# Scan stage: turned states copied two tiles at a time, relu of the step size on VectorE, step-size projections three beats apart

## The chip, the cores and the metric

One core of one Trainium2 chip runs the program. Its engines are TensorE (PE; its weight loads are rows of their own, PEld), VectorE (DVE), ScalarE (ACT), GpSimd (POOL) and SyncE (SP), which issues the DMA transfers. The metric is the device time of one execution in microseconds.

## What is computed

The program is a stack of layers over 2 x 2048 tokens of width 256: a butterfly feed-forward layer, a Mamba layer, the feed-forward layer again, a mixture of experts, sparse attention, and the experts again. The change lies in the Mamba layer:

```python
x_dbl = u @ x_proj_w.T
dt = rmsnorm(x_dbl[..., :R], dt_ln_w)
Bm = rmsnorm(x_dbl[..., R:R + N], b_ln_w)
Cm = rmsnorm(x_dbl[..., R + N:], c_ln_w)
dt = jax.nn.softplus(dt @ dt_proj_w.T + dt_proj_b)
A = -jnp.exp(A_log)
dA = jnp.exp(dt[..., None] * A)
dBu = (dt * u)[..., None] * Bm[:, :, None, :]
def step(h, inp):
    dA_t, dBu_t = inp
    h = dA_t * h + dBu_t
    return (h, h)
y = jnp.einsum('lbin,bln->bli', h_seq, Cm)
y = y + u * D
y = y * jax.nn.silu(gate)
return y @ out_proj_w.T
```

There are 512 inner channels (I), 16 states to each (N), and R is 64.

## The kernel before

`mamba_block` takes the 4096 tokens in 8 blocks of 512 (BLK). The channels are 4 groups k of 128 partitions. A *beat* is one scan: one state of one group over 512 tokens. A block has 4 groups x 16 states = 64 beats (BEATS), the whole stage 512. Four beats with the same group are a unit (QS = 4). Beat t in this text is counted within its block, and beat 68 is beat 4 of the next one.

The engines' orders are written by one loop over t (TIMES), in which each engine has a lag of its own against the scan:

- ScalarE makes the decay factor dA of beat t + 2 (`make_dA`, line 993) into one of three PSUM tiles `dA_ps`. It waits until the scan three beats before has freed the tile.
- GpSimd makes dBu for two beats at once (line 933), into five buffers, so at most about ten beats ahead.
- VectorE scans (line 1094) from `dA_ps` and `dBu` into `h`, a unit's four states into one of three buffers.
- TensorE turns the states with the identity (`turn_h`, line 1191): at odd t the tiles t - 5 and t - 4, four transposes each, into `hT_ps`. Two PSUM buffers of 128x512 are used in turn, so a tile waits until the copy two tiles back is done.
- ScalarE copies each turned tile to SBUF (`take_hT`, line 1006), at even t: tile t - 6, the dA, tile t - 5. Four SBUF buffers.
- TensorE multiplies the tiles by C (`times_C`, line 1203) at even t, tiles t - 8 and t - 7, into `yT_ps`.

The work of the next block and the last one is spread over the beats by a table of slots (SLOT): the convolution's 4 x 4 taps (line 1145, into `A_ps`), silu with its two table loads (lines 960 to 962), `x_proj` (1155), the norm, the turn of its result (1163), the four step-size projections `dt_proj` (1168, at beats 40, 42, 44, 46) into the one PSUM tile `B_ps`, `soften` one beat after each, Exp and Ln over 128x2048 (980, 985, beats 48 and 49), GpSimd's `make_dt`, the turn of y (1214), the skip and gate on VectorE (1099, 1105), and the output matmuls (1178), four pieces for each of two pairs, the second pair at beats 47 to 50, with its addition on VectorE (1111) at beat 52. Softplus is made as relu(z) + ln(1 + exp(-|z|)): `soften` is two ScalarE passes over the same PSUM tile, Abs (973) and Relu (975), and the next projection waits until both have read it.

Every engine works through its instructions in this order, and semaphores make one wait for another. SyncE issues the DMAs of a block in one queue: store of the last output (line 881), behind it the loads of B for the next block's quarters 1 to 3 (`Bq`, line 872), the residual input (877), the gate (854).

## Time and profile before

| what | value |
|---|---|
| median of 3 runs | 3295.17 us (3292.82 to 3295.32) |
| profiled execution | 3293.37 us |
| its span, first to last instruction | 3291.6 us |
| mean granted TensorE clock | 0.908 of full speed |
| scans of the Mamba stage | 490.7 to 1288 us of the span |
| busy, whole span | PE 81%, PEld 66%, DVE 58%, ACT 52%, POOL 42% |

Times in the rows are in us from the start of the span, unless marked ns. A row of a timeline has its start, how long its group lasts, the engine and the line, and in square brackets how long the engine had been idle before it and what it is thought to have waited for. A start minus the start before is what an instruction holds of its engine; it can be less than the duration, since the end of one overlaps the next. An fp32 matmul with a moving operand appears as two rows (x2 for one).

### The profile page before, as it was taken

Reading aid. Unit: us, or ns where it says so; the run is one execution under the profiler, and the core shown is the slowest. Engines: PE = TensorE matmul, PEld = TensorE weight load, DVE = VectorE, ACT = ScalarE, POOL = GpSimd, SP = SyncE. Lnnn points to the kernel's source line nnn. Section 1 sums busy time; section 2 is a strip of 40 time slices with the busy share of each in tenths; the row PEclk is TensorE's granted clock in tenths of the full one; section 3 lists DMA queues with packets and bytes.
Section 4 is the critical chain, followed back from the end, with each engine's and each line's share of the span. In section 5 each row is a group of like instructions: output and inputs, shape, how many; then the busy total and the mean of one; then the engine's idle time right before and its main releaser. Section 6 shows DMA issues by size and latency. Waiting matters only on the chain. (4 is left out here: it accounts for less than half of the span.)

```text
span 3291.6 us, 54380 instructions
## 1 busy us (share of the span) xinstructions
PE 2659.4 (81%) x20561; PEld 2182.1 (66%) x20624; DVE 1921.7 (58%) x3154; ACT 1724.4 (52%) x3178; POOL 1366.4 (42%) x744
## 2 busy tenths in 40 slices
PE   1797957888888886998499996748888887399993
PEld 1687825665666665797389995536666666389992
DVE  7653218888888897654533334636666665533334
ACT  1542428888998896542154542226555562254540
POOL 6110019889888895111267761000000001276750
PEclk7898978999999999997599998779999996599996
DMA  6112742233323331115323224765555556223316
GB/s 247 65 46 64 212 93 58 64 91 79 74 58 68 78 79 59 39 33 193 101 86 102 86 62 133 259 165 112 110 113 113 108 99 206 83 81 105 100 49 212
DMA packets 280768, 344.02 MB, mean 105 GB/s; under 512 B 29939, under 2 KB 222325, under 8 KB 277844
## 3 DMA queue, kind: packets, MB, share of 16 engines
q1 hardware_dynamic: 262484, 297.59, 33.8%
q0 software_dynamic: 12288, 31.60, 3.0%
...
## 5 line engine op out<-in xcount | busy, mean ns | idle before, releaser
L933 POOL TENSOR_TENSOR mam_dBu<-mam_Bq,mam_dtu 128x1024 f32<-128x1024 f32 x256 | 603.0, 2387 | 36.2 <-DVE mam_h L1094 20.5
L1094 DVE TENSOR_TENSOR_SCAN mam_h<-mam_dA_ps,mam_h_last,mam_dBu 128x512 f32<-128x512 f32 x384 | 466.1, 1266 | 63.1 <-ACT mam_dA_ps L993 42.6
L1191 PE MATMUL mam_hT_ps<-g_ident,mam_h 128*128 128x128 f32 x2048 | 330.7, 297 | 73.2 <-ACT mam_hT L1006 70.2
L1191 PEld LDWEIGHTS mam_hT_ps<-g_ident,mam_h 128*128 128x128 f32 x2048 | 272.4, 196 | 163.0 <-ACT mam_hT L1006 116.9
L993 ACT ACTIVATE mam_dA_ps<-mam_dt,g_neg_A 128x512 f32<-128x512 f32 x512 | 364.8, 713 | 19.1 <-DVE mam_h L1094 17.8
L1713 ACT ACTIVATE expert_hid_high<-expert_h_ps,expert_b 128x512 fp32r<-128x512 f32 x256 | 176.1, 688 | 352.0 <-PE expert_h_ps L98 325.4
L1006 ACT COPY mam_hT<-mam_hT_ps 128x512 f32<-128x512 f32 x512 | 307.5, 601 | 62.5 <-PE mam_hT_ps L1191 62.0
L102 DVE TENSOR_TENSOR expert_hid_low<-expert_h_ps,expert_hid_high 128x512 fp32r<-128x512 f32 x256 | 177.1, 692 | 231.8 <-ACT expert_h_ps L1713 231.8
L1339 POOL TENSOR_TENSOR route_rstd<-route_mv,g_minus_half 128x4 f32<-128x4 f32 x16 | 19.4, 1214 | 678.0 <-DVE route_mv L1355 678.0
L2269 ACT ACTIVATE att_probs<-att_S_ps,att_shift 128x256 f32<-128x256 f32 x512 | 200.6, 475 | 190.9 <-DVE att_shift L2177 187.4
L96 PE MATMUL expert_y_ps<-expert_w_high,expert_hid_high 128*128 128x256 f32 x1024 | 285.9, 279 | 0.0
L97 PE MATMUL expert_y_ps<-expert_w_high,expert_hid_low 128*128 128x256 f32 x1024 | 283.5, 277 | 0.0
L98 PE MATMUL expert_y_ps<-expert_w_low,expert_hid_high 128*128 128x256 f32 x1024 | 283.3, 277 | 0.0
L1632 POOL DMA_INDIRECT done<-expert_y,g_send x128 | 127.5, 996 | 217.5 <-DVE expert_y L1746 203.2
L96 PE MATMUL expert_h_ps<-expert_xT_high,expert_w_high 128*128 128x512 f32 x512 | 201.9, 394 | 7.4 <-DVE expert_xT_low L102 7.4
L98 PE MATMUL expert_h_ps<-expert_xT_low,expert_w_high 128*128 128x512 f32 x512 | 203.4, 397 | 0.0
L97 PE MATMUL expert_h_ps<-expert_xT_high,expert_w_low 128*128 128x512 f32 x512 | 202.7, 396 | 0.0
L2173 DVE TENSOR_REDUCE att_top_w<-att_S_ps 128x4 f32<-128x1024 f32 x128 | 156.8, 1225 | 75.7 <-PE att_S_ps L2344 75.2
L1622 POOL DMA_INDIRECT expert_x<-rows,g_fetch x128 | 131.8, 1030 | 163.2 <-issue 95.9
L1746 DVE TENSOR_TENSOR expert_y<-expert_y_ps,expert_b 128x256 f32<-128x256 f32 x128 | 54.5, 426 | 239.9 <-PE expert_y_ps L98 239.9
L97 PEld LDWEIGHTS expert_y_ps<-expert_w_high,expert_hid_low 128*128 128x128 f32 x1024 | 192.6, 188 | 0.1
L98 PEld LDWEIGHTS expert_y_ps<-expert_w_low,expert_hid_high 128*128 128x128 f32 x1024 | 192.5, 188 | 0.0
...
## 6 DMA issues: line engine op xcount, KB each, us to landing
...
att_Kw<-k_parts SPq DMA_DIRECT2D x128, 256.0 KB, 4.9
...
att_qz<-q_parts SPq DMA_DIRECT2D x128, 128.0 KB, 5.5
...
```

Source lines behind the costliest of these rows:

```text
L96: nc.tensor.matmul(out, lhs[0], rhs[0], start=start, stop=False)
L97: nc.tensor.matmul(out, lhs[1], rhs[0], start=False, stop=False)
L98: return nc.tensor.matmul(out, lhs[0], rhs[1], start=False, stop=stop)
L102: return engine.tensor_tensor(low, x, high.bitcast(F32), ALU.subtract)
L933: nc.gpsimd.tensor_tensor(dBu[b // 2 % NB][:], Bq[q][:, m:m + 2, :], dtu[:, k:k + 1, :].to_broadcast([P, 2, BLK]), ALU.mult)\
L993: nc.scalar.activation(dA_ps[b % NA][:], dt[c % 2][:, k, :], ACT.Exp, scale=g["neg_A"][:, k, st:st + 1]).then_inc(s["dA_ready"], 1)
L1006: nc.scalar.copy(hT[e % NT_][:], hT_ps[e % NP][:]).then_inc(s["hT_taken"], 1)
L1094: nc.vector.tensor_tensor_scan(h[U % NH][:, m, :], dA_ps[b % NA][:], dBu[b // 2 % NB][:, m % 2, :], first, ALU.mult, ALU.add).then_inc(s[" ...
L1191: t = nc.tensor.transpose(hT_ps[e % NP][:, j * P:(j + 1) * P], flat[:, tile * QS + j::NTB], g["ident"][:])
L1713: nc.scalar.activation(h, h_ps[n % NHP][:], ACT.Relu, bias=b1[e % 2][:, m:m + 1], scale=1.0)\
L2173: nc.vector.tensor_reduce(top_w[:, h], S_ps[gr % 2][:], AX.X, ALU.max).then_inc(s["tops"], 1)
L2269: nc.scalar.activation(probs[gr][:, h, :], S_ps[gr % 2][:, h, :], ACT.Exp, bias=shift[:, hh:hh + 1], scale=0.25).then_inc(s["exp_done"], 1)
```

## The change

Three things, all in `mamba_block`.

The turned states are handled in pairs. `hT_ps` is one tile of two PSUM banks in place of two tiles, `hT` is two tiles of 128x1024 in place of four of 128x512, and ScalarE takes both tiles with one copy of 128x1024, ahead of the two dA. TensorE's eight transposes wait for the copy of the pair before, and the products with C wait for the copy of the whole pair.

The relu of `soften` moves from ScalarE to VectorE: `tensor_scalar` with add and max, out of the same PSUM tile, one beat after the Abs pass. It waits for the Abs pass, and frees `B_ps`.

The slots: `dt_proj` at 40, 43, 46, 49; `soften` at 41, 44, 47, 50; `relu` at 42, 45, 48, 51; Exp and Ln at 52 and 53; the second pair of output matmuls at 51 to 54 (`out` 179), its addition at 56 (`take_out` 184).

```diff
-        NB, NH, NT_, NA, NP = 5, 3, 4, 3, 2
+        NB, NH, NT_, NA = 5, 3, 2, 3
...
-        hT = [r.sb(f"hT{b}", [P, BLK]) for b in range(NT_)]
+        hT = [r.sb(f"hT{b}", [P, 2, BLK]) for b in range(NT_)]
...
-        hT_ps = [r.ps(f"hT_ps{i}", [P, BLK]) for i in range(NP)]
+        hT_ps = r.ps("hT_ps", [P, 2, BLK])
...
-                    mean=29, pow=36, scale=36, turn=37, xdT=39, dt_proj=(40, 42, 44, 46), soften=(41, 43, 45, 47),
-                    soft_exp=48, soft_log=49, make_dt=(60, 76, 92, 108), make_CB=68,
+                    mean=29, pow=36, scale=36, turn=37, xdT=39, dt_proj=(40, 43, 46, 49), soften=(41, 44, 47, 50),
+                    relu=(42, 45, 48, 51), soft_exp=52, soft_log=53, make_dt=(60, 76, 92, 108), make_CB=68,
...
-                    finish=(91, 107, 123, 139), out=(141, 175), take_out=(146, 180))
+                    finish=(91, 107, 123, 139), out=(141, 179), take_out=(146, 184))
...
-                wait(act, "dtu_ready", IB * (n - 2) + k + 1)
                 nc.scalar.activation(soft[:, k, :], B_ps[:], ACT.Abs, bias=b_dt[:, k:k + 1], scale=1.0)\
                     .then_inc(s["softened"], 1)
-                nc.scalar.activation(dt[n % 2][:, k, :], B_ps[:], ACT.Relu, bias=b_dt[:, k:k + 1], scale=1.0)\
-                    .then_inc(s["B_taken"], 1)
...
-            def take_hT(e):
-                act.wait_ge(s["hT_full"], e + 1)
-                wait(act, "C_done", e + 1 - NT_)
-                nc.scalar.copy(hT[e % NT_][:], hT_ps[e % NP][:]).then_inc(s["hT_taken"], 1)
+            def take_hT(pair):
+                act.wait_ge(s["hT_full"], 2 * pair + 2)
+                wait(act, "C_done", 2 * (pair + 1 - NT_))
+                nc.scalar.copy(hT[pair % NT_][:], hT_ps[:]).then_inc(s["hT_taken"], 1)
...
+            def relu(n, k):
+                dve.wait_ge(s["softened"], IB * n + k + 1)
+                wait(dve, "dtu_ready", IB * (n - 2) + k + 1)
+                nc.vector.tensor_scalar(dt[n % 2][:, k, :], B_ps[:], b_dt[:, k:k + 1], 0.0, ALU.add, ALU.max)\
+                    .then_inc(s["B_taken"], 1)
...
-                wait(pe, "hT_taken", e + 1 - NP)
+                if e % 2 == 0:
+                    wait(pe, "hT_taken", e // 2)
...
-                pe.wait_ge(s["hT_taken"], e + 1)
+                pe.wait_ge(s["hT_taken"], e // 2 + 1)
```

ScalarE around the last Abs pass, Exp and Ln. First the kernel before; `mam_dA_ps` is the decay factor, `mam_hT` the turned state in SBUF, `mam_soft` the buffer of the softplus, `mam_h_last` the state kept for the next block:

```order
ACTIVATE mam_soft<-mam_B_ps,mam_b_dt 128x512
ACTIVATE mam_dt1<-mam_B_ps,mam_b_dt 128x512
COPY mam_hT2<-mam_hT_ps0 128x512
ACTIVATE mam_dA_ps2<-mam_dt0,g_neg_A 128x512
COPY mam_hT3<-mam_hT_ps1 128x512
COPY mam_h_last<-mam_h2 128x4
ACTIVATE mam_soft<-mam_soft 128x2048
ACTIVATE mam_dA_ps0<-mam_dt0,g_neg_A 128x512
ACTIVATE mam_soft<-mam_soft 128x2048
COPY mam_hT0<-mam_hT_ps0 128x512
```

The same place on ScalarE in the changed kernel:

```order
ACTIVATE mam_soft<-mam_B_ps,mam_b_dt 128x512
ACTIVATE mam_dA_ps0<-mam_dt1,g_neg_A 128x512
COPY mam_hT1<-mam_hT_ps 128x1024
ACTIVATE mam_dA_ps1<-mam_dt1,g_neg_A 128x512
COPY mam_h_last<-mam_h1 128x4
ACTIVATE mam_soft<-mam_soft 128x2048
ACTIVATE mam_dA_ps2<-mam_dt1,g_neg_A 128x512
ACTIVATE mam_soft<-mam_soft 128x2048
COPY mam_hT0<-mam_hT_ps 128x1024
```

The pass into `mam_dt` is gone from ScalarE, one copy stands where two stood with a dA between them, and Exp comes two beats after the last Abs pass, where it came one beat after.

TensorE from the last step-size projection (`mam_xdT,mam_w_dt`) on, before; the convolution is `mam_hs,mam_diag`, the output matmuls `mam_w_out`, the turn `g_ident,mam_h`, the product with C `mam_yT_ps`:

```order
MATMUL mam_B_ps<-mam_xdT,mam_w_dt 128x512
MATMUL mam_hT_ps0<-g_ident,mam_h2 128x128 x4
MATMUL mam_hT_ps1<-g_ident,mam_h2 128x128 x4
MATMUL mam_B_ps<-mam_w_out,mam_gate0 128x256 x2
MATMUL mam_yT_ps<-mam_hT0,mam_CB1 32x128 x4
MATMUL mam_yT_ps<-mam_hT1,mam_CB1 32x128 x4
MATMUL mam_B_ps<-mam_w_out,mam_gate0 128x256 x2
MATMUL mam_hT_ps0<-g_ident,mam_h0 128x128 x4
MATMUL mam_hT_ps1<-g_ident,mam_h0 128x128 x4
MATMUL mam_B_ps<-mam_w_out,mam_gate0 128x256 x2
```

The same in the changed kernel:

```order
MATMUL mam_B_ps<-mam_xdT,mam_w_dt 128x512
MATMUL mam_yT_ps<-mam_hT1,mam_CB1 32x128 x8
MATMUL mam_A_ps<-mam_hs,mam_diag 128x512
MATMUL mam_hT_ps<-g_ident,mam_h0 128x128 x8
MATMUL mam_A_ps<-mam_hs,mam_diag 128x512
MATMUL mam_B_ps<-mam_w_out,mam_gate0 128x256 x2
MATMUL mam_yT_ps<-mam_hT0,mam_CB1 32x128 x8
MATMUL mam_A_ps<-mam_hs,mam_diag 128x512
MATMUL mam_B_ps<-mam_w_out,mam_gate0 128x256 x2
MATMUL mam_hT_ps<-g_ident,mam_h1 128x128 x8
```

The last projection stands at beat 49, just ahead of the convolution's taps, and three of the four output pieces now stand beside a tap.

## Rows read from the trace of the kernel before

**Rows 1.** Busy time by stretch, 700 to 800 us: from:to, length, each engine's busy (instructions)

```profile
700.00:800.00 100.00, 87.73 (x872) 61.95 (x871) 85.76 (x84) 89.19 (x163) 86.54 (x41) 0.98 0.31 72
```

**Rows 2.** Groups by line: count, busy us, mean ns, idle us before, releasers

```profile
L1094 DVE TENSOR_TENSOR_SCAN mam_h<-mam_dA_ps,mam_h_last,mam_dBu 128x512 f32<-128x512 f32 x384 | 466.1, 1266 | 63.1 <-ACT mam_dA_ps L993 42.6 <-POOL mam_dBu L933 20.0 <-issue 0.2
...
L1006 ACT COPY mam_hT<-mam_hT_ps 128x512 f32<-128x512 f32 x512 | 307.5, 601 | 62.5 <-PE mam_hT_ps L1191 62.0
```

**Rows 3.** Timeline of VectorE, one block; the scans ahead of which it idled

```profile
775.32 1.28 DVE L1094 TENSOR_TENSOR_SCAN mam_h<-mam_dA_ps,mam_h_last,mam_dBu 128x512 f32<-128x512 f32 x1 [1.71 <-POOL mam_dBu L933]
...
778.20 1.28 DVE L1094 TENSOR_TENSOR_SCAN mam_h<-mam_dA_ps,mam_h_last,mam_dBu 128x512 f32<-128x512 f32 x1 [1.60 <-ACT mam_dA_ps L993]
...
785.33 1.28 DVE L1094 TENSOR_TENSOR_SCAN mam_h<-mam_dA_ps,mam_h_last,mam_dBu 128x512 f32<-128x512 f32 x1 [0.41 <-ACT mam_dA_ps L993]
...
786.92 1.28 DVE L1094 TENSOR_TENSOR_SCAN mam_h<-mam_dA_ps,mam_h_last,mam_dBu 128x512 f32<-128x512 f32 x1 [0.31 <-ACT mam_dA_ps L993]
...
798.78 3.67 DVE L1094 TENSOR_TENSOR_SCAN mam_h<-mam_dA_ps,mam_h_last,mam_dBu 128x512 f32<-128x512 f32 x3 [1.07 <-ACT mam_dA_ps L993]
...
822.97 1.28 DVE L1094 TENSOR_TENSOR_SCAN mam_h<-mam_dA_ps,mam_h_last,mam_dBu 128x512 f32<-128x512 f32 x1 [1.06 <-ACT mam_dA_ps L993]
...
825.57 0.69 DVE L1111 TENSOR_TENSOR mam_xr<-mam_B_ps,mam_xr 128x512 f32<-128x512 f32 x1 [1.32 <-PE mam_B_ps L1178]
...
830.35 7.16 DVE L1094 TENSOR_TENSOR_SCAN mam_h<-mam_dA_ps,mam_h_last,mam_dBu 128x512 f32<-128x512 f32 x6 [2.90 <-POOL mam_dBu L933]
...
839.04 1.28 DVE L1094 TENSOR_TENSOR_SCAN mam_h<-mam_dA_ps,mam_h_last,mam_dBu 128x512 f32<-128x512 f32 x1 [1.54 <-ACT mam_dA_ps L993]
...
867.76 2.46 DVE L1094 TENSOR_TENSOR_SCAN mam_h<-mam_dA_ps,mam_h_last,mam_dBu 128x512 f32<-128x512 f32 x2 [0.19 <-ACT mam_dA_ps L993]
...
871.09 2.46 DVE L1094 TENSOR_TENSOR_SCAN mam_h<-mam_dA_ps,mam_h_last,mam_dBu 128x512 f32<-128x512 f32 x2 [0.87 <-ACT mam_dA_ps L993]
...
874.44 1.28 DVE L1094 TENSOR_TENSOR_SCAN mam_h<-mam_dA_ps,mam_h_last,mam_dBu 128x512 f32<-128x512 f32 x1 [0.90 <-ACT mam_dA_ps L993]
```

**Rows 4.** Timeline of ScalarE around the silu

```profile
821.69 0.58 ACT L1006 COPY mam_hT<-mam_hT_ps 128x512 f32<-128x512 f32 x1 [2.58 <-PE mam_hT_ps L1191]
...
822.17 0.70 ACT L993 ACTIVATE mam_dA_ps<-mam_dt,g_neg_A 128x512 f32<-128x512 f32 x1
...
822.80 0.59 ACT L1006 COPY mam_hT<-mam_hT_ps 128x512 f32<-128x512 f32 x1
...
824.57 1.28 ACT L960 ACT_TABLE_LOAD   x1
...
829.57 0.70 ACT L993 ACTIVATE mam_dA_ps<-mam_dt,g_neg_A 128x512 f32<-128x512 f32 x1
```

**Rows 5.** Groups of ScalarE by line and shape, columns as in rows 2

```profile
L975 ACT ACTIVATE mam_dt<-mam_B_ps,mam_b_dt 128x512 f32<-128x512 f32 x32 | 22.6, 706 | 0.0
...
L2286 ACT COPY att_PTs<-att_T_ps 128x512 f32<-128x512 f32 x32 | 18.7, 586 | 26.2 <-PE att_T_ps L2385 26.2
...
L2291 ACT COPY att_OT<-att_T_ps 128x256 f32<-128x256 f32 x32 | 11.9, 372 | 23.5 <-PE att_T_ps L2408 23.5
```

**Rows 6.** Timeline of TensorE, beat 79

```profile
821.05 1.06 PE L1191 MATMUL mam_hT_ps<-g_ident,mam_h 128*128 128x128 f32 x8
821.94 1.02 PE L1145 MATMUL mam_A_ps<-mam_hs,mam_diag 128*128 128x512 f32 x2
822.80 1.03 PE L1178 MATMUL mam_B_ps<-mam_w_out,mam_gate 128*128 128x256 f32 x4
```

**Rows 7.** Groups of VectorE by line and shape, columns as in rows 2

```profile
L2192 DVE COPY att_PT<-att_T_ps 128x512 f32<-128x512 f32 x128 | 87.8, 686 | 5.0 <-PE att_T_ps L2363 4.3
...
L1360 DVE TENSOR_SCALAR route_x<-route_x,route_mv,route_rstd 128x256 f32<-128x256 f32 x64 | 22.0, 407 | 0.0
```

**Rows 8.** Timelines of SyncE and GpSimd, the loads of Bq

```profile
780.51 4.71 SPq L872 DMA_DIRECT2D mam_Bq<-bc_T  x3
...
791.80 4.69 POOL L933 TENSOR_TENSOR mam_dBu<-mam_Bq,mam_dtu 128x1024 f32<-128x1024 f32 x2 [2.30 <-DMA mam_Bq<-bc_T]
```

More of the change, by code:

```diff
@@ L1017, in _ @@
                 if t % 2 == 0 and 0 <= t - EVAC_LAG < ALL:
-                    take_hT(t - EVAC_LAG)
+                    take_hT((t - EVAC_LAG) // 2)
                 if 0 <= t + AHEAD < ALL:
                     make_dA(t + AHEAD)
-                if t % 2 == 0 and 0 <= t - EVAC_LAG < ALL:
-                    take_hT(t - EVAC_LAG + 1)
                 if t % QS == 0 and 0 < t <= ALL:
@@ L1122, in _ @@
                 for k in range(IB):
+                    n = due(t, SLOT["relu"][k])
+                    if n is not None:
+                        relu(n, k)
                     n = due(t, SLOT["skip"][k])
@@ L1187, in turn_h @@
                     pe.wait_ge(s["scanned"], QS * (U + 1))
-                wait(pe, "hT_taken", e + 1 - NP)
+                if e % 2 == 0:
+                    wait(pe, "hT_taken", e // 2)
                 flat = h[U % NH][:].rearrange("p m t -> p (m t)")
                 for j in range(QS):
-                    t = nc.tensor.transpose(hT_ps[e % NP][:, j * P:(j + 1) * P], flat[:, tile * QS + j::NTB], g["ident"][:])
+                    t = nc.tensor.transpose(hT_ps[:, e % 2, j * P:(j + 1) * P], flat[:, tile * QS + j::NTB], g["ident"][:])
                 t.then_inc(s["hT_full"], 1)
```

2 lines of the change are left out of this document (1 added, 1 removed).

## The prediction, made before the changed kernel was run

> **What bounds the kernel now.** The change touches one stage, the scan of `mamba_block`, so I read the busy time by stretch first. Between 700 and 800 us all four compute engines are busy 86 to 89% [rows 1]: nobody is idle for long, and no single engine is the bound. The groups of instructions say whom the clockwork hangs on. VectorE's scans take 1.27 us each and it waits 63.1 us before the 384 of the one form, mostly for the decay factors that ScalarE makes (dA) [rows 2]. ScalarE's hT copies waited 62.5 us, nearly all for TensorE's transposes [rows 2]. So ScalarE, in program order, passes TensorE's delays on to VectorE.
>
> Then VectorE's own timeline over one block of 64 beats, from the scan at 775.32 us (beat 51, counted back from the skip addition of beat 58) to the same scan one block later, 102.0 us on [rows 3]. Its gaps are the map of the stage: 1.71 and 1.60 (ScalarE runs Exp and Ln over 128x2048), 0.41, 0.31, 1.07, 1.06 (transposes late behind convolution and output matmuls), 1.32 (output matmuls late), 2.90 (silu), 1.54, and 0.19, 0.87 and 0.90 (ScalarE runs two softplus passes every other beat). That is 13.9 us a block; the rest is VectorE at work, a scan every 1.19 us (7.16 us for six, in the row at 830.35). A scan ahead of a gap shows 1.28 us, so each gap costs 0.09 more than it shows. The 2.90 gap is put down to GpSimd, but the scan starts at 830.35 and the dA started at 829.57 with 0.70 us of run ends at 830.27 [rows 3, 4]: it was ScalarE, back from silu and its two table loads, which began at 824.57.
>
> **Part 1, copies in pairs: what ScalarE saves.** A copy takes 372 ns for 256 columns and 586 ns for 512 [rows 5], so 0.836 ns a column and 158 ns beside; 1024 columns come to 1.01 us. In a row copies start the next instruction 0.48 us after their own start (821.69, 822.17) [rows 4], so one ends under its successor by some 0.11 us. Two copies cost 0.95 us of the engine, one double copy 0.90: 0.05 us saved for each pair, 1.6 us a block. It buys time only where ScalarE is what VectorE waits for, some ten pairs a block: 0.5 us at most. The Trainium skill (Perfetto Trace Analysis, Optimizing Scalar/DVE Operations) states about 51 ns of access overhead for ScalarE on PSUM; the 0.05 agrees.
>
> **Part 2, copies in pairs: what the path pays.** Before, a copy starts when four transposes are done: first transpose 821.05, copy 821.69, dA 822.17, so the dA comes 1.12 us after the turn began [rows 4, 6]. After, all eight must be done, 1.06 us plus some 0.05, and the copy holds ScalarE 0.90: the dA comes 2.0 us after. Where TensorE is early this is free; where ScalarE stands waiting for TensorE the next dA is 0.9 us later. Besides, the two banks are one buffer now: turn, copy, turn is a loop of 1.06 + 0.05 + 1.01 + 0.05 = 2.17 us. Two scans take 2.38, so the loop fits, with 0.2 to spare. I followed the engines through one block, each start being the later of its engine and what it waits for:
> - Beats 60 to 66: convolution taps (about 0.9 us each; 821.94 to 822.80 [rows 6]) stand between the turns. The dA of beat 64 comes 0.5 us late; the 1.07 gap follows as before. +0.5.
> - Beat 82 (the 1.06 gap): dA +0.9, but after one scan VectorE waits 1.32 us for the output matmul anyway. +0.
> - Silu: 0.45 longer until ScalarE enters it and 0.4 more until dA after it; less what the start was late already. +0.7.
> - Beat 90 (the 1.54 gap): TensorE needs both tiles of the previous pair copied before it starts, where it needed one. Its turn starts 1.0 us late, the dA 1.8 late, VectorE 0.6 later than it already is; 0.2 of it goes where it would wait for x_proj. +0.4.
>
> Sum: +1.6 us a block. The other end: if none of the four is absorbed, 4 x 0.9 = 3.6; if each late turn is covered by VectorE's lead, 0. I take 1.6, since the rows at 825.57 and 830.35 decide for each place.
>
> **Part 3, relu to VectorE, dt projections three beats apart, Exp and Ln four later.** ScalarE loses four relus, 706 ns each and 0.58 of the engine with the overlap: 2.3 us. VectorE gains four. No relu from PSUM on VectorE is in the trace. Nearest: a copy of 128x512 out of PSUM at 686 ns, and a two-scalar operation of 128x256 in SBUF at 407 ns, so 0.68 for 512 [rows 7]; less the 0.09 by which scans overlap, 0.60 of the engine. Ends: 0.5 and 0.75; 2.4 us a block, none hidden, because VectorE now leads there. In return the gaps 0.19, 0.87 and 0.90 vanish [rows 3], 2.2 us with their 0.09 each, against three relus of 0.60: -0.4. Through Exp and Ln: ScalarE enters with its lead whole and is held 5.8 us over two beats (a copy 0.90, two dA at 0.63, as from 822.17 to 822.80 [rows 4], and two passes over 2048 columns, by the line of part 1 some 1.8 each), while TensorE has four taps and output pieces at 0.9 besides its turn of 0.89 and the products with C, some 5 us, at the same time. I get gaps of 0.3, 2.1 and 0.8 and 0.2 before the output addition, 3.4 us, and the fourth relu, 4.0; before, 1.71, 1.60, 0.41 and 0.31 with 0.09 each were 4.4: -0.4. Together -0.8 a block.
>
> **Part 4, the load queue.** The second output pair and its addition come four beats later, so SyncE issues the store and behind it the three loads of Bq (780.51 on) four beats later, with the relu some 5.6 us. GpSimd already waits 2.30 us for the first, 11.3 us after its issue, at 791.80 [rows 8]. Now it waits about 8 us. Its product for beat 68 is then done 0.7 (addition) + 0.4 (store) + 11.3 + 2.35 (half of 4.69) = 14.8 us after the addition at beat 56 began. VectorE needs it after 0.7, nine beats (785.33 to 798.78, 13.45) and two scans, 16.5 us. Hidden with 1.7 us left; I count 0.
>
> **Sum.** -0.8 + 1.6 = +0.8 a block, seven transitions, +5.6; prologue and last tile, where copy and relu lie bare, +0.8. The profiled execution took 3293.4 us (span 3291.6 us, and 1.8 around it), so 3299.8; the median of the runs shown is 1.8 above it: **3302 us**.
>
> The same page of the Trainium skill says in that section that grouping into larger operations helps if the engine is saturated, but that where ScalarE is not saturated and causes bubbles on others, breaking up instructions may complete work sooner. The row of 700 to 800 us shows ScalarE 89% busy with bubbles on VectorE, between the two cases; by the first rule rival 1 follows, by the second the pairing alone loses, as in part 2.
>
> **Rivals.**
> 1. *Faster: the smoothing counts, not the latency.* If VectorE's lead covers the late turns (part 2 at 0) and the gaps at Exp and Ln shrink to half of 3.3 us because TensorE's and ScalarE's bursts now coincide, a block gains 0.8 + 1.6 = 2.4, 17 us in all: 3278; for the half of it 3287. For it: VectorE's gap at 825.57 absorbs one place already. Against: dA has three buffers only, so the lead is under two scans. 25%.
> 2. *Slower: the single buffer bites everywhere.* The loop of 2.17 us has 0.2 us to spare against two scans. If handing over costs 0.15 us more at each of its two ends, it is 2.47, and each of some 16 undisturbed pairs a block loses 0.09, and pairs in which ScalarE catches up after a stall (some 8, at 0.95 + 1.26 = 2.2 now) lose 0.27: 3.6 us a block, 29 in all beside the 6: about 3325. It decides from a loop of 2.38 on. 15%.
> 3. *Slower: GpSimd starves.* If Bq lands more than 1.7 us later than I think, VectorE waits for the product of beat 68. Each further us costs one, up to 3 a block: up to 3320. Loads that are issued together with the gate's share the engines. 8%.
> 4. *The change doesn't do what it says:* the dt projections spaced out make no difference since TensorE waits there anyway, everything else cancels: 3295. It is in my own range.
>
> **Chances.** My forecast holds with 52%: 3290 to 3310, the four places each half or double. A measurement of this kernel can tell about 0.2%, 6.6 us. Of the forecast's 52%, 24 lie above 3301.8, 26 within, 2 below; rivals 2 and 3 add 23 to slower; rival 1 gives 22 to faster and 3 to same. Faster 0.24, same 0.29, slower 0.47. The range goes from 3282 to 3319; it leaves out the far part of rivals 1 and 2.
>
> **What would show it.** Copies of 128x1024 at 1.01 us, 256 of them, ScalarE busy some 20 us less over the stage; relu rows on VectorE near 0.69. In VectorE's timeline no gaps between beats 42 and 50, gaps of about 2 us at Exp and Ln, 3.3 or more after silu, about 2.2 at beat 90, and TensorE's wait for the hT copy once a pair, not twice. GpSimd's wait for Bq near 8 us with no VectorE wait behind it; if VectorE waits for dBu at beat 68, part 4 was wrong. Six scans in a row above 7.15 us would mean that the loop is the bound. The block period should go from 102.0 to 102.8 us; below 101 the latency was hidden and rival 1 holds.

## The result, and the profile after

| | before | after |
|---|---|---|
| median of six runs each | 3294.80 us (3292.73 to 3296.14) | 3307.42 us (3304.04 to 3312.38) |
| ratio, 95% interval | | 1.0044 (1.0033 to 1.0054) |
| profiled execution, its span | 3293.37, 3291.6 us | 3304.04, 3302.3 us |
| mean granted TensorE clock | 0.908 | 0.909 |

The changed kernel is 12.6 us slower; 3302 was forecast, with 3282 to 3319, which is 6.8 above the 3295.2 that were known of the kernel before. Busy time by stretch, the row that answers to [rows 1] (same columns):

```profile
700.00:800.00 100.00, 83.98 (x844) 60.98 (x843) 87.60 (x85) 83.44 (x124) 85.24 (x40) 0.95 0.26 66
```

ScalarE is 83% busy, not 89, and VectorE 88%, not 86: work has moved as the diff says, and the stage is longer all the same. The groups that answer to [rows 2, 7], same columns:

```profile
L1089 DVE TENSOR_TENSOR_SCAN mam_h<-mam_dA_ps,mam_h_last,mam_dBu 128x512 f32<-128x512 f32 x384 | 466.5, 1264 | 64.5 <-ACT mam_dA_ps L990 34.0 <-issue 23.0 <-POOL mam_dBu L933 7.0
...
L1089 DVE TENSOR_TENSOR_SCAN mam_h<-mam_dA_ps,mam_dBu 128x512 f32<-128x512 f32 x128 | 149.0, 1208 | 38.4 <-POOL mam_dBu L933 19.2 <-ACT mam_dA_ps L990 13.2 <-issue 5.9
...
L1106 DVE TENSOR_SCALAR mam_dt<-mam_B_ps,mam_b_dt 128x512 f32<-128x512 f32 x32 | 23.5, 733 | 13.4 <-ACT mam_soft L972 13.4
...
L1073 DVE TENSOR_TENSOR mam_CB<-mam_Cf,mam_emask 128x2048 f32<-128x2048 f32 x8 | 25.3, 3161 | 0.0
...
L1003 ACT COPY mam_hT<-mam_hT_ps 128x1024 f32<-128x1024 f32 x256 | 258.6, 1010 | 88.4 <-PE mam_hT_ps L1196 84.8
```

Copies take 1010 ns, 256 of them; the relu takes 733 ns on VectorE. The 384 scans of the first row still wait 64.5 us. The other 128, those of the first block of each sequence, waited 38.4 us, and 55.7 in the kernel before:

```profile
L1094 DVE TENSOR_TENSOR_SCAN mam_h<-mam_dA_ps,mam_dBu 128x512 f32<-128x512 f32 x128 | 149.0, 1211 | 55.7 <-POOL mam_dBu L933 30.9 <-ACT mam_dA_ps L993 20.3 <-issue 4.4
```

So all scans together wait 103 us where they waited 119, and the four relus a block, 23.5 us in all, are more than that. The copies wait 88.4 us, nearly all of it for TensorE, where it was 62.5: ScalarE has 49 us less of copies (258.6 for 307.5) and waits 26 us longer for them.

VectorE's timeline from the output addition of one block (beat 82, the copied `mam_xr`) to that of the next answers to [rows 3]:

```profile
728.10 0.69 DVE L1112 TENSOR_TENSOR mam_xr<-mam_B_ps,mam_xr 128x512 f32<-128x512 f32 x1 [0.44 <-PE mam_B_ps L1182]
...
733.79 2.46 DVE L1089 TENSOR_TENSOR_SCAN mam_h<-mam_dA_ps,mam_h_last,mam_dBu 128x512 f32<-128x512 f32 x2 [3.81 <-issue]
736.88 2.46 DVE L1089 TENSOR_TENSOR_SCAN mam_h<-mam_dA_ps,mam_h_last,mam_dBu 128x512 f32<-128x512 f32 x2 [0.63 <-ACT mam_dA_ps L990]
740.00 2.46 DVE L1089 TENSOR_TENSOR_SCAN mam_h<-mam_dA_ps,mam_h_last,mam_dBu 128x512 f32<-128x512 f32 x2 [0.66 <-issue]
743.91 1.28 DVE L1089 TENSOR_TENSOR_SCAN mam_h<-mam_dA_ps,mam_h_last,mam_dBu 128x512 f32<-128x512 f32 x1 [1.45 <-ACT mam_dA_ps L990]
...
745.75 0.55 DVE L1042 COPY mam_xd<-mam_B_ps 128x384 f32<-128x384 f32 x1
...
786.12 1.28 DVE L1089 TENSOR_TENSOR_SCAN mam_h<-mam_dA_ps,mam_h_last,mam_dBu 128x512 f32<-128x512 f32 x1 [0.63 <-ACT mam_dA_ps L990]
789.42 1.28 DVE L1089 TENSOR_TENSOR_SCAN mam_h<-mam_dA_ps,mam_h_last,mam_dBu 128x512 f32<-128x512 f32 x1 [2.03 <-ACT mam_dA_ps L990]
...
792.98 1.28 DVE L1089 TENSOR_TENSOR_SCAN mam_h<-mam_dA_ps,mam_h_last,mam_dBu 128x512 f32<-128x512 f32 x1 [0.50 <-POOL mam_dBu L933]
...
802.18 2.46 DVE L1089 TENSOR_TENSOR_SCAN mam_h<-mam_dA_ps,mam_h_last,mam_dBu 128x512 f32<-128x512 f32 x2 [0.79 <-issue]
805.58 3.80 DVE L1089 TENSOR_TENSOR_SCAN mam_h<-mam_dA_ps,mam_h_last,mam_dBu 128x512 f32<-128x512 f32 x3 [0.94 <-ACT mam_dA_ps L990]
809.30 3.71 DVE L1073 TENSOR_TENSOR mam_CB<-mam_Cf,mam_emask 128x2048 f32<-128x2048 f32 x1
812.93 7.15 DVE L1089 TENSOR_TENSOR_SCAN mam_h<-mam_dA_ps,mam_h_last,mam_dBu 128x512 f32<-128x512 f32 x6
...
831.50 1.28 DVE L1089 TENSOR_TENSOR_SCAN mam_h<-mam_dA_ps,mam_h_last,mam_dBu 128x512 f32<-128x512 f32 x1 [1.93 <-ACT mam_dA_ps L990]
833.22 0.69 DVE L1112 TENSOR_TENSOR mam_xr<-mam_B_ps,mam_xr 128x512 f32<-128x512 f32 x1 [0.44 <-PE mam_B_ps L1182]
```

The gaps ahead of 786.12, 789.42 and 792.98 are Exp and Ln, the last of them by way of GpSimd, whose step-size work waits 3.42 us for the Ln in this block; there is none at the projections any more, where three stood. After silu the gap is 3.81, and behind it stand 0.63, 0.66 and 1.45 where there was only 1.54.

For the comparison by stretch I use three marks in each block: the output addition, the copy of `x_dbl` (beat 91 or so, 745.75 above) and `make_CB` (beat 68, 809.30). The same marks before, with the last block's skip addition (1290.44):

```profile
723.19 0.69 DVE L1111 TENSOR_TENSOR mam_xr<-mam_B_ps,mam_xr 128x512 f32<-128x512 f32 x1 [1.32 <-PE mam_B_ps L1178]
...
738.80 0.56 DVE L1047 COPY mam_xd<-mam_B_ps 128x384 f32<-128x384 f32 x1
...
802.37 3.00 DVE L1078 TENSOR_TENSOR mam_CB<-mam_Cf,mam_emask 128x2048 f32<-128x2048 f32 x1
...
1290.44 0.76 DVE L1099 SCALAR_TENSOR_TENSOR mam_A_ps<-mam_u,mam_skip,mam_A_ps 128x512 f32<-128x512 f32 x1 [5.43 <-PE mam_A_ps L1214]
```

From the first to the second 15.61 us were needed and are now 17.65; 63.57 and 63.55 from there to `make_CB`; 23.20 and 23.92 to the next addition. As a mean of the six periods that the profile shows whole (620.76 to 1227.06 before, 623.61 to 1240.09 after):

| us a block | addition to `x_dbl` | to `make_CB` | to the next addition | sum |
|---|---|---|---|---|
| before | 15.5 | 63.0 | 22.6 | 101.05 |
| pairs alone (e1) | 17.85 | 64.1 | 22.5 | 104.5 |
| after | 16.8 | 62.75 | 23.2 | 102.75 |
| relu and slots alone (e2) | 15.9 | 61.55 | 22.05 | 99.5 |
| e2, copies in a row, buffer handed over whole (e13) | 15.7 | 62.2 | 22.3 | 100.2 |
| e13, both tiles turned before a copy (e14) | 16.75 | 63.0 | 22.9 | 102.6 |

The forecast had one block, counted at another place, go from 102.0 to 102.8; the mean went up by 1.7.

The last block in the changed kernel:

```profile
1274.35 14.21 DVE L1089 TENSOR_TENSOR_SCAN mam_h<-mam_dA_ps,mam_h_last,mam_dBu 128x512 f32<-128x512 f32 x12 [1.10 <-POOL mam_dBu L933]
...
1308.07 0.76 DVE L1094 SCALAR_TENSOR_TENSOR mam_A_ps<-mam_u,mam_skip,mam_A_ps 128x512 f32<-128x512 f32 x1 [7.11 <-PE mam_A_ps L1219]
```

From the copy of the first `x_dbl` to the first scan the four relus in a row cost 0.2 us (29.66 to 29.85). The 2.3 us before that copy are no part of the change: over the fourteen kernels of this study the copy stood between 461.0 and 465.9, with either form of the relu and of the copies. The last block and its tail took 67.98 us from 1240.09, before 63.38: the last turned states come 1.7 us later (7.11 for 5.43), and VectorE waits for GpSimd at 1274.35, which it did not. In all the stage (first `x_dbl` copy to the first statistics of the next layer, 1310.07 and 1327.37) is 15.0 us longer. The rest of the program, which the change doesn't touch, was 6.6 us shorter in this one execution (1974.9 for 1981.5; over the fourteen profiled executions of this study it lay between 1974.9 and 1983.6).

### The profile page after: what moved, and what is told of

It reads as the page before. It is cut to its first block and busy times, and to the rows that moved or that the text cites. A ratio compares the mean times of both kernels' runs of the same rounds, so it can differ in the third digit from the quotient of the medians.

```text
span 3302.3 us, 53957 instructions
## 1 busy us (share of the span) xinstructions
PE 2633.3 (80%) x20624; PEld 2174.9 (66%) x20624; DVE 1944.6 (59%) x3186; ACT 1699.6 (51%) x2890; POOL 1363.7 (41%) x744
## 3 DMA queue, kind: packets, MB, share of 16 engines
q8 instruction: 162, 2.65, 0.4%
## 5 line engine op out<-in xcount | busy, mean ns | idle before, releaser
L1089 DVE TENSOR_TENSOR_SCAN mam_h<-mam_dA_ps,mam_h_last,mam_dBu 128x512 f32<-128x512 f32 x384 | 466.5, 1264 | 64.5 <-ACT mam_dA_ps L990 34.0
L1196 PE MATMUL mam_hT_ps<-g_ident,mam_h 128*128 128x128 f32 x2048 | 301.7, 293 | 103.6 <-ACT mam_hT L1003 98.3
L990 ACT ACTIVATE mam_dA_ps<-mam_dt,g_neg_A 128x512 f32<-128x512 f32 x512 | 348.3, 693 | 37.1 <-DVE mam_h L1089 33.6
L1003 ACT COPY mam_hT<-mam_hT_ps 128x1024 f32<-128x1024 f32 x256 | 258.6, 1010 | 88.4 <-PE mam_hT_ps L1196 84.8
L1344 POOL TENSOR_TENSOR route_rstd<-route_mv,g_minus_half 128x4 f32<-128x4 f32 x16 | 19.4, 1215 | 674.0 <-DVE route_mv L1360 674.0
```

The lines of the kernel that those rows point to most:

```text
L990: nc.scalar.activation(dA_ps[b % NA][:], dt[c % 2][:, k, :], ACT.Exp, scale=g["neg_A"][:, k, st:st + 1]).then_inc(s["dA_ready"], 1)
L1003: nc.scalar.copy(hT[pair % NT_][:], hT_ps[:]).then_inc(s["hT_taken"], 1)
L1089: nc.vector.tensor_tensor_scan(h[U % NH][:, m, :], dA_ps[b % NA][:], dBu[b // 2 % NB][:, m % 2, :], first, ALU.mult, ALU.add).then_inc(s[" ...
L1196: t = nc.tensor.transpose(hT_ps[:, e % 2, j * P:(j + 1) * P], flat[:, tile * QS + j::NTB], g["ident"][:])
```

## The experiments

The medians of before lay between 3292.8 and 3294.8 us in the comparisons, which were made on different chips: a difference of less than some 3 us between kernels of two comparisons (e1 to e4; e8 to e11; e5, e6, e13 and e14) says nothing. "Block" is the period of the table above, from the profiled execution.

### Which part costs: the pairs alone (e1), relu and slots without the pairs (e2), the slots alone (e8)

e1 is the kernel before with the `hT` edits of the diff and nothing else.

> Only the pairing of the turned states is changed (one two-bank buffer, one copy of 128x1024); relu on ScalarE and all slots as before. Theory A (the pairing costs latency wherever ScalarE waits for TensorE: after silu, at beat 90, and it leaves TensorE idle long enough for its clock to fall): about 1.6 to 2.3 us a block, 11 to 16 us, so 3306 to 3311 us against 3295. Theory B (the four relus and the later slots are the cost, 2.6 us of VectorE a block; the pairing is neutral and saves ScalarE 0.05 us a pair): 3292 to 3296 us.

e2 is the changed kernel with single tiles again:

```diff
-            def take_hT(pair):
-                act.wait_ge(s["hT_full"], 2 * pair + 2)
+            def take_hT(e):
+                act.wait_ge(s["hT_full"], e + 1)
...
-                if e % 2 == 0:
-                    wait(pe, "hT_taken", e // 2)
+                wait(pe, "hT_taken", e + 1 - NP)
```

> Only relu on VectorE and the new slots; two single hT buffers and two copies as before. Theory A: the relus are paid by the gaps they close (-0.8 us a block), the loads of Bq that are issued four beats later cost back 0.85 us a block by the collision of GpSimd's products with make_CB: 3293 to 3297 us. Theory B: 2.6 us a block more on VectorE, little back: 3303 to 3312 us.

e8 is the kernel before with the new table of slots, the relu left on ScalarE.

```diff
-                    mean=29, pow=36, scale=36, turn=37, xdT=39, dt_proj=(40, 42, 44, 46), soften=(41, 43, 45, 47),
-                    soft_exp=48, soft_log=49, make_dt=(60, 76, 92, 108), make_CB=68,
+                    mean=29, pow=36, scale=36, turn=37, xdT=39, dt_proj=(40, 43, 46, 49), soften=(41, 44, 47, 50),
+                    soft_exp=52, soft_log=53, make_dt=(60, 76, 92, 108), make_CB=68,
```

> The kernel before with the new slots alone (projections three beats apart, Exp and Ln, second output pair and its addition four beats later); the relu stays on ScalarE. It tells what of the 11 us that relu and slots bring together comes from the order. Theory A (spacing is what counts: ScalarE gets 1.14 us of softplus each third beat in place of each second, VectorE is spared four relus of 0.64 us): 3280 to 3287 us, as good as with the relu moved. Theory B (ScalarE stays the late one at beats 41 to 53, so the relu must go too): 3289 to 3296 us.

| kernel | median us | ratio, 95% | block |
|---|---|---|---|
| e1, pairs alone | 3317.7 | 1.0074 (1.0060 to 1.0087) | 104.5 |
| e2, relu and slots | 3283.5 | 0.9966 (0.9952 to 0.9980) | 99.5 |
| e8, slots alone | 3290.2 | 0.9991 (0.9976 to 1.0006) | 100.3 |

The pairs cost more than Theory A had for them (3306 to 3311), and relu and slots are faster than either theory allowed. The pairs cost 23 us by themselves and 24 on top of e2; relu and slots gain 11. The slots alone can't be told from no change, so the relu has to go with them; the relu without the slots was not run. VectorE's timeline of e2 over the same stretch:

```profile
719.11 1.28 DVE L1091 TENSOR_TENSOR_SCAN mam_h<-mam_dA_ps,mam_h_last,mam_dBu 128x512 f32<-128x512 f32 x1 [0.91 <-ACT mam_dA_ps L990]
721.71 0.69 DVE L1114 TENSOR_TENSOR mam_xr<-mam_B_ps,mam_xr 128x512 f32<-128x512 f32 x1 [1.32 <-PE mam_B_ps L1184]
...
726.59 7.16 DVE L1091 TENSOR_TENSOR_SCAN mam_h<-mam_dA_ps,mam_h_last,mam_dBu 128x512 f32<-128x512 f32 x6 [3.00 <-issue]
735.22 1.28 DVE L1091 TENSOR_TENSOR_SCAN mam_h<-mam_dA_ps,mam_h_last,mam_dBu 128x512 f32<-128x512 f32 x1 [1.47 <-ACT mam_dA_ps L990]
...
777.50 1.28 DVE L1091 TENSOR_TENSOR_SCAN mam_h<-mam_dA_ps,mam_h_last,mam_dBu 128x512 f32<-128x512 f32 x1 [0.41 <-ACT mam_dA_ps L990]
780.38 1.28 DVE L1091 TENSOR_TENSOR_SCAN mam_h<-mam_dA_ps,mam_h_last,mam_dBu 128x512 f32<-128x512 f32 x1 [1.60 <-ACT mam_dA_ps L990]
782.21 0.69 DVE L1114 TENSOR_TENSOR mam_xr<-mam_B_ps,mam_xr 128x512 f32<-128x512 f32 x1 [0.54 <-PE mam_B_ps L1184]
...
795.84 3.66 DVE L1091 TENSOR_TENSOR_SCAN mam_h<-mam_dA_ps,mam_h_last,mam_dBu 128x512 f32<-128x512 f32 x3 [1.08 <-ACT mam_dA_ps L990]
```

One gap of 3.00 after silu, one of 1.47; Exp and Ln cost 0.41 and 1.60 and 0.54 for the addition, 2.55 us together, with pairs 3.16. At the transposes between the taps 1.08, with pairs 0.79 and 0.94.

### What in the pair costs: the handover, the wait, the order (e9, e10, e11, e13, e14)

The pairing is four edits: both copies stand ahead of the dA; TensorE may start only when the whole pair is copied; ScalarE may start only when the whole pair is turned; and the two copies are one instruction. All five runs are made from e2.

e9, TensorE's half:

```diff
-                wait(pe, "hT_taken", e + 1 - NP)
+                wait(pe, "hT_taken", e // 2 * 2)
```

> Relu and slots as in the changed kernel, single tiles and two copies as before, but TensorE waits for both copies of the pair before it turns the next pair: the single buffer's handover alone. Against 3283.5 us without it. Theory H (the handover is the price of pairing, through the turns that start later and the idle that slows TensorE's clock): +12 to +24 us, 3295 to 3308. Theory L (the price is the late dA behind a copy that waits for both tiles): +0 to +6 us, 3283 to 3290.

e10, ScalarE's half:

```diff
-                act.wait_ge(s["hT_full"], e + 1)
+                act.wait_ge(s["hT_full"], e // 2 * 2 + 2)
```

> Relu and slots as in the changed kernel, buffers freed tile by tile as before, but ScalarE waits for both tiles to be turned before it copies the first (0.45 us later where TensorE is late). Theory L: a good part of the 24 us between 3283.5 and the changed kernel, +6 to +12 us. Theory H: +0 to +4 us.

e11, the order:

```diff
                     take_hT(t - EVAC_LAG)
+                    take_hT(t - EVAC_LAG + 1)
                 if 0 <= t + AHEAD < ALL:
                     make_dA(t + AHEAD)
-                if t % 2 == 0 and 0 <= t - EVAC_LAG < ALL:
-                    take_hT(t - EVAC_LAG + 1)
```

> Relu and slots as in the changed kernel, single tiles as before, but both copies stand ahead of the two dA, as the double copy does: the dA comes 0.48 us (one copy) plus the second tile's turn later where TensorE is late. Theory L: +10 to +20 us, 3293 to 3304, since this holds the whole 0.9 us of delay. Theory H: +0 to +6 us.

e13 has the edits of e9 and e11 together:

```diff
-                wait(pe, "hT_taken", e + 1 - NP)
+                wait(pe, "hT_taken", e // 2 * 2)
...
                     take_hT(t - EVAC_LAG)
+                    take_hT(t - EVAC_LAG + 1)
```

> Relu and slots as in the changed kernel, two copies of 128x512; TensorE waits for both before it turns the next pair (as in e9), but both copies now stand ahead of the dA (as in e11), so the loop turn, copies, turn is 0.64 + 0.48 + 0.58 + 0.05 = 1.75 us where it was 2.37 in e9. Theory P (what costs is the length of the loop against two scans of 2.38 us): most of e9's 20 us goes, 3284 to 3291. Theory Q (any handover of the whole pair costs, since TensorE can turn nothing while ScalarE copies): 3298 to 3306.

e14 adds the edit of e10 to e13; it differs from the changed kernel only in that the pair is copied by two instructions.

```diff
-                act.wait_ge(s["hT_full"], e + 1)
+                act.wait_ge(s["hT_full"], e // 2 * 2 + 2)
```

> e13 and also ScalarE waits for both tiles to be turned before the first copy: the changed kernel in all but the double copy, which stands as two of 128x512 in a row (0.95 us of ScalarE in place of 0.90, loop 1.11 + 0.48 + 0.58 + 0.05 = 2.22 us in place of 2.17). Both theories: within 5 us of the changed kernel's 3307, a little above, if the double copy itself is neutral. If the double copy has a price or gain of its own that the path shows, the difference is that.

| kernel | median us (range) | ratio, 95% | block |
|---|---|---|---|
| e9 | 3304.0 (3299.9 to 3306.7) | 1.0033 (1.0019 to 1.0047) | 102.0 |
| e10 | 3302.2 (3295.8 to 3305.4) | 1.0031 (1.0021 to 1.0041) | 101.8 |
| e11 | 3282.2 (3278.8 to 3294.6) | 0.9972 (0.9956 to 0.9989) | 99.7 |
| e13 | 3290.0 (3285.3 to 3296.5) | 0.9993 (0.9984 to 1.0001) | 100.2 |
| e14 | 3311.5 (3305.5 to 3313.3) | 1.0052 (1.0039 to 1.0065) | 102.6 |

- The order costs nothing on balance (e11 against e2, -1.3 us, ranges overlap). A dA that comes a copy later was the heart of the latency theory, and the 10 to 20 us that this theory gave e11 did not come.
- The handover costs 20.5 us where a dA stands between the copies (e9 against e2), but 7.8 where they stand in a row (e13 against e11): read so, it matters how long after the turn the last copy ends, as Theory P had it (3284 to 3291 for e13).
- Waiting for both tiles costs 18.7 us (e10 against e2) and 21.5 (e14 against e13). Either theory had given e10 less, 12 us at most. On the path e2, e11, e13, e14 it is the dearest edit; made alone on e2, the handover costs as much (20.5). What an edit costs depends on those made before it.
- One instruction for two gives back 4.1 us (3311.5 to 3307.4), which the ranges don't settle: they overlap, and by the ratios (1.0052, 1.0044) it is 2.6.

So e2, e11, e13, e14, after is a path of single steps: -1.3, +7.8, +21.5, -4.1, in all 23.9. By the ratios, which take out the chip, they are +2.0, +6.9, +19.4 and -2.6.

Where VectorE pays is seen from its idle time ahead of each scan and of the work just before it, as a mean of the same six blocks:

| us idle a block, by beats | 64 to 66 | 82, 83 | 84 (silu) | 85 to 91 | 42 to 58 |
|---|---|---|---|---|---|
| before | 1.15 | 2.45 | 3.0 | 1.55 | 6.2 |
| pairs alone (e1) | 1.85 | 2.45 | 3.8 | 3.1 | 6.65 |
| e2 | 1.15 | 2.15 | 3.0 | 1.9 | 2.55 |
| e11 | 1.55 | 2.1 | 3.45 | 0.9 | 2.6 |
| e13 | 1.55 | 2.25 | 3.45 | 1.25 | 2.75 |
| e14 | 1.9 | 2.35 | 3.9 | 1.85 | 3.25 |
| after | 1.85 | 2.2 | 3.8 | 2.0 | 3.05 |

The late dA of e11 is not hidden. It costs 0.4 us at beats 64 to 66 and 0.5 at silu, as the latency theory says, and 1.0 comes back at beats 85 to 91; what brings it back stays open. VectorE's timeline of e11, silu and beat 90, where e2 has 3.00 and 1.47:

```profile
724.91 7.16 DVE L1090 TENSOR_TENSOR_SCAN mam_h<-mam_dA_ps,mam_h_last,mam_dBu 128x512 f32<-128x512 f32 x6 [3.48 <-issue]
...
732.87 1.28 DVE L1090 TENSOR_TENSOR_SCAN mam_h<-mam_dA_ps,mam_h_last,mam_dBu 128x512 f32<-128x512 f32 x1 [0.80 <-ACT mam_dA_ps L990]
```

In e11 the second copy waits for the second tile, so the dA stands behind all eight transposes there too. What e14 adds is that the first copy no longer runs beside the turn of the second tile, and that costs at four of the five places, 0.3 to 0.6 us each.

The waits in the stretch 590 to 1280 us (waiting engine and group, what it waits for: sum, count, the longest), e2, e14 and the changed kernel in turn:

```profile
ACT mam_hT L1003 <- PE mam_hT_ps L1197: 49.6, 46, 2.6
```

```profile
ACT mam_hT L1003 <- PE mam_hT_ps L1196: 66.0, 67, 2.8
```

```profile
ACT mam_hT L1003 <- PE mam_hT_ps L1196: 70.2, 73, 2.9
```

ScalarE's wait for TensorE is 49.6 us in e2, 47.8 in e11, 50.1 in e13, 66.0 in e14 and 70.2 in the changed kernel: the edit of e14 adds 16 us of waiting and 21 to the time, that of e13 adds 2. The sum does not order the kernels: the changed one waits longer than e14 and is no slower, and e9 and e10 wait 78.4 and 76.2 us and are faster than e14. VectorE's timeline of e14, the stretch of silu:

```profile
731.97 2.46 DVE L1090 TENSOR_TENSOR_SCAN mam_h<-mam_dA_ps,mam_h_last,mam_dBu 128x512 f32<-128x512 f32 x2 [3.93 <-POOL mam_dBu L933]
735.12 4.83 DVE L1090 TENSOR_TENSOR_SCAN mam_h<-mam_dA_ps,mam_h_last,mam_dBu 128x512 f32<-128x512 f32 x4 [0.69 <-ACT mam_dA_ps L990]
```

Here the gaps of the changed kernel are back, 3.93 and 0.69 where e2 has 3.00 and none.

Behind silu a loop of turn and copy, each waiting for the other, bounds the scans. TensorE has stood idle for 3.70 us and works at a granted clock of 0.50, the lower of its two levels (1.2 GHz of 2.4). The changed kernel, its turns and copies, then the row of the stretch, whose eighth column is the granted clock:

```profile
733.16 1.97 PE L1196 MATMUL mam_hT_ps<-g_ident,mam_h 128*128 128x128 f32 x8 [3.70 <-ACT mam_hT L1003]
...
735.17 1.01 ACT L1003 COPY mam_hT<-mam_hT_ps 128x1024 f32<-128x1024 f32 x1 [0.86 <-PE mam_hT_ps L1196]
...
736.33 1.94 PE L1196 MATMUL mam_hT_ps<-g_ident,mam_h 128*128 128x128 f32 x8 [0.18 <-DVE mam_h L1089]
...
738.30 1.01 ACT L1003 COPY mam_hT<-mam_hT_ps 128x1024 f32<-128x1024 f32 x1 [0.82 <-PE mam_hT_ps L1196]
```

```profile
733.00:739.00 6.00, 5.66 (x37) 4.87 (x38) 4.58 (x4) 4.32 (x8) 5.33 (x3) 0.50 0.00 0
```

The second turn starts 0.15 us after the copy has ended (735.17 and 1.01). The row names a scan as what it waited for; by the code it waits for that copy, and for a unit whose scans had ended before 730. The two turns are 3.17 us apart, the copies 3.13, and the pairs of scans that hang on them 3.09 and 3.12 (733.79, 736.88, 740.00), where two scans need 2.38. In e2 TensorE is as slow at that place, and its six scans in a row from 726.59 have no gap, since a copy there runs beside the turn of the other tile:

```profile
728.83 1.97 PE L1197 MATMUL mam_hT_ps<-g_ident,mam_h 128*128 128x128 f32 x8
```

As a mean this puts 0.9 us of idle time at beats 86 and 88 of the changed kernel; 0.7 of it is missing again at beats 90 and 91. With the pairs alone (e1) nothing comes back, and beats 85 to 91 pay 1.55. The low clock is not the price by itself: the mean granted clock of the six blocks is 0.97 in e2, e11, e13, e14 and the changed kernel alike.

From the durations at the full clock such a loop is an estimated 1.75 us in e13, 2.17 after, 2.22 in e14, 2.37 in e9 and some 2.42 in e10, which does not order the kernels: e9 and e10, the longest, are faster than e14. With the turn at 0.98 us a tile, as it is at the low clock, the same sums give some 2.65 in e13, 2.8 in e9 and e10, 3.1 in the changed kernel and in e14; e2 and e11 have no such loop. That is the order of the six medians, but e5, with a loop as long as the changed kernel's, is 7 us faster. It is an estimate made after the runs, and the table shows time lost also at beats 42 to 66, away from silu; no run holds the clock or lengthens the loop alone, so it is not shown to be the one cause.

### The dA ahead of the double copy (e5)

The changed kernel, with the dA of beat t + 2 first and the copy of the pair behind it.

```diff
+                if 0 <= t + AHEAD < ALL:
+                    make_dA(t + AHEAD)
                 if t % 2 == 0 and 0 <= t - EVAC_LAG < ALL:
                     take_hT((t - EVAC_LAG) // 2)
-                if 0 <= t + AHEAD < ALL:
-                    make_dA(t + AHEAD)
```

> The changed kernel with ScalarE's dA of an even beat ahead of the double copy instead of behind it. Theory L (the dA behind the copy, 0.9 us later where TensorE is late, is what VectorE pays for): most of the 24 us returns, 3284 to 3292. Theory P (loop length): the copy is 0.63 us later where ScalarE is behind and the loop gets longer, no gain or a loss: 3303 to 3315.

3299.97 us (3291.7 to 3308.0), ratio 1.0019 (1.0009 to 1.0029), block 100.9. It gives back 7 of the 24 us, where the latency theory had wanted 3284 to 3292. The other theory had 3303 to 3315, so both were missed. One dA of the two escapes the wait and the next one doesn't; that this is why only 7 came back is argued, not shown.

### The load queue and make_CB (e3, e4, e6)

GpSimd in the changed kernel, answering to [rows 8]:

```profile
802.00 4.70 POOL L933 TENSOR_TENSOR mam_dBu<-mam_Bq,mam_dtu 128x1024 f32<-128x1024 f32 x2 [2.13 <-DMA mam_Bq<-bc_T]
808.49 6.74 POOL L933 TENSOR_TENSOR mam_dBu<-mam_Bq,mam_dtu 128x1024 f32<-128x1024 f32 x2 [1.80 <-DMA mam_Bq<-bc_T]
...
917.92 4.70 POOL L933 TENSOR_TENSOR mam_dBu<-mam_Bq,mam_dtu 128x1024 f32<-128x1024 f32 x2 [7.59 <-DMA mam_Bq<-bc_T]
```

GpSimd waits 2.13 and 1.80 us for `Bq` in this block (2.30 and 0.80 before), and 7.59 for the second in the next, where VectorE then waits 1.76 and 1.32 us for the products. The second product pair now falls upon `make_CB` (809.30): it took 6.74 us, not 4.70, and `make_CB` 3.71. One block on, `make_CB` ran while GpSimd stood waiting for `Bq`, and took 2.27 us:

```profile
912.94 2.27 DVE L1073 TENSOR_TENSOR mam_CB<-mam_Cf,mam_emask 128x2048 f32<-128x2048 f32 x1
...
920.33 3.55 DVE L1089 TENSOR_TENSOR_SCAN mam_h<-mam_dA_ps,mam_dBu 128x512 f32<-128x512 f32 x3 [1.76 <-POOL mam_dBu L933]
```

e3 is the changed kernel with the store behind the loads in SyncE's queue; e4 is e2 with the same edit.

```diff
-                if c >= 1:
-                    store_out(c - 1)
                 if c + 1 < NBLK:
                     for q in range(1, NQ):
                         load_B(c + 1, q)
+                if c >= 1:
+                    store_out(c - 1)
```

> The changed kernel with one edit in SyncE's queue: the store of the last output is issued behind the loads of Bq, so the loads no longer wait for the output addition at beat 56. Theory A (the queue costs 0.85 us a block through make_CB and more where GpSimd starves, as at 920 and 928 us of the trace): 3307.4 falls by 6 to 10 us, to 3298 to 3302, and make_CB goes from 3.16 to about 2.8 us mean. Theory C (the queue is covered, GpSimd's lead of eight beats hides it): no change, 3305 to 3309 us.

> Relu on VectorE and the new slots, single hT buffers as before, store behind the loads of Bq. Theory A: gain of parts 3 without the costs of parts 2 and 4, and GpSimd's old wait of 2.3 us goes too: 3287 to 3292 us, faster than both kernels. Theory B: 3302 to 3310 us.

e3: 3303.8 us (3301.7 to 3309.7), ratio 1.0033 (1.0023 to 1.0043), block 102.7. e4: 3288.9 us (3282.7 to 3301.0), 0.9984 (0.9973 to 0.9995), block 100.6, slower than e2 by 5 us. In e3 the loads come early and GpSimd no longer waits for them, but `make_CB` is as long as before the edit, since another GpSimd operation now falls upon it:

```profile
808.65 3.20 POOL L923 TENSOR_TENSOR mam_dtu<-mam_dt,mam_u 128x512 f32<-128x512 f32 x1
```

The product of step size and input took 3.20 us at 808.65, not 1.28, and `make_CB` has a mean of 3166 ns (3161 without the edit). So the store ahead of the loads is at most 4 us of the changed kernel's time, and their ranges overlap; in e2 the same edit loses. The length of `make_CB` isn't set by the loads but by what GpSimd does just then. The means of `make_CB` in e2 and e4 are 2580 and 3779 ns; times eight that is 9.6 us for the 5 lost.

e6 is the changed kernel with `make_CB` eight beats earlier.

```diff
-                    relu=(42, 45, 48, 51), soft_exp=52, soft_log=53, make_dt=(60, 76, 92, 108), make_CB=68,
+                    relu=(42, 45, 48, 51), soft_exp=52, soft_log=53, make_dt=(60, 76, 92, 108), make_CB=60,
```

> The changed kernel with make_CB at beat 60 in place of 68, where GpSimd stands still for the loads of Bq, so that the two don't run together: make_CB 2.3 us in place of 3.16 and GpSimd's pair of products 4.7 in place of 6.7. Theory A (the collision costs 0.85 us a block): 3299 to 3303 us against 3307. Theory C (hidden in the gaps behind): 3305 to 3309.

3301.8 us (3297.4 to 3307.5), ratio 1.0024 (1.0014 to 1.0035), block 102.5. The time is in the range forecast and the reason is not: `make_CB` became longer, not shorter, 3815 ns as a mean. In the block of 796.46 it took 4.21 us: it began 0.28 us behind a product of GpSimd, which did not stand still there. GpSimd's pairs of products of this block are unhurt (4.68 and 4.71 us). The 5.6 us that were won can be GpSimd's or a different place in ScalarE's lead, and I leave it there: the two terms weren't told apart.

### The version that beats both kernels

e2 (3283.5 us, 0.9966 of before) and e11 (3282.2 us, 0.9972, the copies in a row) are faster than before and after; their own ranges overlap. It is the changed kernel without its pairing.

## Why the prediction was right and wrong

**The sign and the range** held: slower by 0.44%, 5.4 us above the forecast. The loss was 12.6 us where the sum had 6.4, and the sum came that near by luck: both of its large parts had the right sign and half their size, and the two errors cancel in part.

**Part 1** held. A double copy takes 1010 ns as worked out, and what it saves, at most 0.5 us a block or 4 in all, agrees with the step from e14 to the changed kernel, 4.1 (2.6 by the ratios), which the overlapping ranges don't prove.

**Part 2** named the cost, and as a part of its own sized it at half: 1.6 us a block were forecast, and the pairs cost 3.25 on top of e2 (99.5 to 102.75) and 3.45 alone (e1). By place, from the table of idle time:

- Beats 60 to 66, forecast 0.5: 0.7, with and without relu and slots. Held.
- Beat 82, forecast 0 because VectorE waits for the output matmul anyway: the scan's gap grew from 0.91 (719.11 in e2) to 1.93 (831.50), the addition's shrank from 1.32 to 0.44, so 0.14; 0.05 as a mean. Held.
- Silu, forecast 0.7: 0.8. Held.
- Beat 90, forecast 0.4: the sum with silu held on top of e2 (1.1 forecast, the first column has 0.9), but the place did not. The gap at beat 90 was to be about 2.2; it was 1.45, and two new ones of 0.63 and 0.66 stand ahead of it at beats 86 and 88, which the loop at the low clock made. In the pairs alone beats 85 to 91 cost 1.55, four times the forecast: this is the term that was too small. The working took the turn at 1.06 us everywhere.
- Exp and Ln, not on the list: 0.5 (2.55 to 3.05 at beats 42 to 58). I had worked out these gaps with pairs in place and booked the result under part 3, so the sum is not wrong by it, but both parts came out too small.
- `make_CB`, not on the list: 3161 ns against 2580, 0.6 in the third column. Against the kernel before (2893) it is 0.3. It belongs to part 4.

The mechanism was also coarser in the text than on the chip: a dA one copy later costs at two places and is won back at a third (e11), and copies that can't run beside the turn cost 21 us more (e14).

**Part 3** had the right sign and, with pairs in place, the right size: the second column went down by 0.25 us where -0.8 of this part and +0.5 of beats 60 to 66 were forecast. The gaps at Exp and Ln came at 0.63, 2.03 and 0.50 for 0.3, 2.1 and 0.8, those at the projections are gone, the relu takes 733 ns for 0.69. Without pairs relu and slots are worth 1.55 us a block (101.05 to 99.5), so as a part of its own -0.8 was half the size; the slots give 0.75 of it (e8, 100.3) and the relu 0.8.

**Part 4** was wrong at its zero. The wait for `Bq` was to be some 8 us in one piece and hidden. It was 7.59 once, in the block of 917.92, and there the slack of 1.7 us was not enough (1.76 and 1.32 on VectorE), as rival 3 had it. In the other blocks it was some 4 to 5 in two pieces, hidden from VectorE but not harmless: what GpSimd does late can fall upon `make_CB`. I had looked at who waits for GpSimd, and not at who runs beside it. In the last block VectorE waits for GpSimd once more, 1.10 at 1274.35. The third column went up by 0.6 us a block for a forecast of 0, which is most of what the block missed (1.7 for 0.8, with 0.2 in the first column); 0.3 of it is `make_CB`. The queue is not shown to be the cause: in e3, where GpSimd no longer waits for `Bq`, the block is still 102.7 and `make_CB` as long, and the medians differ by 4 us with overlapping ranges.

**Prologue and tail**: +0.8 was forecast for both. The four relus cost 0.2, the last pair 1.7. The stage so came out 15.0 us longer in the profiled execution for a forecast of 6.4: six blocks 10.2, the last block and tail 4.3, the first 0.6. The medians, which don't rest on one execution, say 12.6.

**The rivals.** The fourth fell. The first fell: the block grew. That of e2, 99.5, is below the 101 named as its mark, but e2 has no pairs and so no late turns to hide. The second is not what happened in undisturbed pairs: six scans in a row take 7.15 us (812.93 to 820.00, like [rows 3]), so the loop doesn't bound them. Of its other half, pairs in which ScalarE catches up after a stall, something is true: behind silu the loop is 3.1 us, and the two pairs of beats 86 and 88 lose 0.6 us each, for the clock and not for the handing over that the rival named. The third was true in one block of seven, and e3, which frees it, is at most 4 us faster.

The Trainium skill (Perfetto Trace Analysis, Optimizing Scalar/DVE Operations) says that grouping can pay where the engine is saturated and that smaller instructions may finish the work sooner where it isn't and makes bubbles elsewhere. With ScalarE 83 to 89% busy the runs side with the second half: the one instruction in place of two gave back 4 us at most and the waits that came with it took 29 (7.8 and 21.5).
